# Biases of a vision block set up by VectorE and GpSimd instead of TensorE, half of a normalisation on GpSimd, and x loaded first

**Profiler page.** How to read it: one execution, slowest core, us unless ns; L and a number is a source line. 1 busy time by engine, 2 the same in 40 slices (tenths; PEclk the granted TensorE clock), 3 DMA queues, 4 the chain that set the end, 5 groups by cost and what they waited for, 6 DMA issues and landing times. The chain is left out here.

```text
span 250.6 us, 4229 instructions; the slowest of 8 cores (248.0 to 250.6 us)
## 1 busy us (share of the span) xinstructions
PE 220.9 (88%) x1434; PEld 165.7 (66%) x1434; DVE 184.6 (74%) x405; ACT 153.2 (61%) x350; POOL 126.3 (50%) x160
## 2 busy tenths in 40 slices
PE   0798388586989999999989989999999999999990
PEld 0653246355867887887778866679677767768780
DVE  0718999979999999998989987274447733744485
ACT  2446389959989561200433156697589497887850
POOL 6029385625686596946651889704620570034040
PEclk9999889779999999999999999999999999999998
DMA  5990000000000000000000000000002000101013
GB/s 105 322 374 14 0 5 0 1 0 0 3 0 4 1 0 3 0 0 0 3 0 3 1 0 0 3 0 0 3 1 84 3 0 0 46 0 46 1 67 101
DMA packets 4255, 7.47 MB, mean 30 GB/s; under 512 B 517, under 2 KB 2952, under 8 KB 3978
## 3 DMA queue, kind: packets, MB, share of 16 engines
q1 hardware_dynamic: 4234, 7.21, 8.8%
HBM read 5.11 MB, written 2.10 MB: 29 GB/s over the span
## 5 line engine op out<-in xcount | busy, mean ns | idle before, releaser
L1544 DVE SCALAR_TENSOR_TENSOR e_keys<-psX,g2c,xs 128x512 f16<-128x512 f32 x32 | 23.8, 748 | 23.9 <-ACT xs L821 23.7
L450 PE MATMUL psP<-w1T,xs 128*128 128x512 f16 x128 | 32.9, 379 | 0.0
L337 PE MATMUL psM<-xs,e_keys 128*128 128x256 f32 x128 | 30.4, 384 | 1.7 <-POOL e_keys L1098 1.7
L467 PE MATMUL psM<-w2T,xs 128*128 128x256 f16 x128 | 29.5, 273 | 0.0
L328 PE MATMUL psK<-wqk_hi,xT_hi 128*128 128x256 f16 x96 | 26.7, 278 | 3.2 <-DVE xT_lo L1397 2.9
L467 PE MATMUL psM<-w2T,e_keys 128*128 128x256 f16 x128 | 29.5, 272 | 0.0
L337 PEld LDWEIGHTS psM<-xs,e_keys 128*128 128x128 f32 x128 | 23.3, 190 | 6.4 <-POOL e_keys L1098 3.7
L328 PE MATMUL psK<-wqk_hi,xT_lo 128*128 128x256 f16 x96 | 26.8, 279 | 0.0
L328 PE MATMUL psK<-wqk_lo,xT_hi 128*128 128x256 f16 x96 | 26.7, 279 | 0.0
L821 ACT ACTIVATE xs<-psX,g2c 128x512 f16<-128x512 f32 x32 | 21.7, 683 | 7.0 <-PE psX L457 7.0
L808 ACT ACTIVATE late<-psP,gelu_scale 128x512 f32<-128x512 f32 x32 | 21.8, 683 | 6.4 <-PE psP L451 6.2
(11 more groups left out here) (166 smaller groups left out, 539.2 us busy)
## 6 DMA issues: line engine op xcount, KB each, us to landing
late<-in_w SPq DMA_DIRECT2D x2, 1024.0 KB, 9.4
out<-y SPq DMA_DIRECT2D x6, 256.0 KB, 2.1
xpad<-in_x SPq DMA_DIRECT2D x3, 264.0 KB, 6.5
late<-in_wqk SPq DMA_DIRECT2D x1, 512.0 KB, 6.9
out<-y SPq DMA_DIRECT2D x4, 128.0 KB, 1.8
late<-in_last SPq DMA_DIRECT2D x1, 384.0 KB, 7.9
xpad<-in_x SPq DMA_DIRECT2D x1, 330.0 KB, 6.3
bc<-in_bc SPq DMA_DIRECT2D x2, 128.0 KB, 6.4
```

The source lines that it names most:

```text
L337: ins = mm(psM[0][:, h * D:(h + 1) * D], e_keys[:, a % ER, t, h * P:(h + 1) * P], xs[:, a % XR, t, :], start=(a == 0 and t == 0 and h == 0 ...
L450: mm(ps[:], xa[:, h, t * P:(t + 1) * P], w1T[:, h, n], start=(k == 0 and xa is x2T_hi[m % 2]), stop=False)
L467: ins = mm(psM[t // 2][:, (t % 2) * D:(t % 2 + 1) * D], ga[:, c % HB, t * P:(t + 1) * P], w2T[:, c, :], start=(c == 0 and t % 2 == 0 and g ...
L1544: stt(g_lo[:, c % HB, :], psX[c % 2][:], g2c[:, c:c + 1], g_hi[:, c % HB, :], ALU.mult, ALU.subtract).then_inc(S["glo_done"], 1)
```

**Timings so far.**

| | before |
|---|---|
| time, median of 3 runs | 252.49 us (251.06 to 252.85) |
| profiled execution | 252.29 us, span 250.6 us |
| TensorE busy | 220.9 us (88%) |
| VectorE busy | 184.6 us (74%) |
| ScalarE busy | 153.2 us (61%) |
| GpSimd busy | 126.3 us (50%) |

**Computes.**

```python
h = tok(x)                     # depthwise 3x3 conv + bias, 64->256 projection, GELU, RMS norm
h = h + attn(layernorm(h))     # 16 heads; softmax over the 16 channels of q and of k
h = h + ffn(layernorm(h))

# attention, linear: no n x n matrix
q, k = softmax(x@Wq + bq), softmax(x@Wk + bk)
d_inv = 1 / (q * k.sum(tokens)).sum(-1)
y = (q @ (k.T @ v)) * d_inv + q
return y @ Wo + bo

# FFN 256 -> 1024 -> 256, both weights ternary
h = layer_norm(x, ln1_g, ln1_b) @ ternary(w1).T + b1
h = layer_norm(gelu(h), ln2_g, ln2_b)
return h @ ternary(w2).T + b2
```

**Modification.** The up product's bias is copied by VectorE into the PSUM bank (`preset`) once the GELU has freed it, and the four matmuls add onto it with `start=False`; for that b1 is broadcast to all partitions. The output bias is added on GpSimd to the z that the product is added to (`add_bo`). GpSimd also takes the epsilons of the z norm, two of the four z tiles of a group (`NORM_Z`), the comparisons of the ternary weights (`under`) and the splitting of small vectors. Blocks 2 to 4 of the convolution have four taps on TensorE in place of three. x is the first load, with the columns loaded from ScalarE's queue; 20 matmuls on zeros run ahead of the first, and a GELU is issued early. The orders of all engines are changed with it. The output product's operands are fp32 as they were.

```diff
-PE_TAPS = (0, 9, 3, 3, 3)
+PE_TAPS = (0, 9, 4, 4, 4)
+WARM = 20
+NORM_Z = "AAPP"
...
# loads
-                load(cols[:], cols_in, "cols_in")
                 load_x(0)
                 load(proj[:], proj_in, "proj_in")
-                load(brow[0:1, :], rows_in_, "rows_in")
...
-                for part in (0, 32):
-                    load(bo_bc[part:part + 1, :], bc_in[:, D:2 * D], "bo_in")
+                load(bo_bc, broadcast(1), "bo_in")
                 load(b2_bc, broadcast(2), "b2_in")
-                for part in B1ROWS:
-                    load(b1f[part:part + 1, :], b1_in, "b1_in")
+                load(b1_bc[:], b1_in.to_broadcast([P, HID]), "b1_in")
...
# TensorE
+                def warm_up():
+                    pe.wait_ge(S["zeros_done"], 1)
+                    for _ in range(WARM):
+                        mm(psX[1][:, 0:D], zeros[:, 0:P], zeros[:], start=True, stop=True)
...
-                               start=(u == 0 and h == 0), stop=False, skip_group_check=True)
-                        ins = mm(psK[j][:, u * D:(u + 1) * D], unit_rows[:], out_bias[:], start=False, stop=True, skip_group_check=True)
+                                     start=(u == 0 and h == 0), stop=(h == KH - 1), skip_group_check=True)
...
-                def up(m, s, free, count):
+                def up(m, s):
...
-                    need(pe, S[free], count)
-                    ps = psP[s % 2]
+                    pe.wait_ge(S["preset_done"], 2 * T * m + s + 1)
                     n = slice(half * HALF, (half + 1) * HALF)
...
-                    mm(ps[:], unit_rows[:], b1_rows[:, n], start=False, stop=True).then_inc(S["f1_done"], 1)
+                    ins.then_inc(S["f1_done"], 1)
...
# ScalarE
+                def load_columns():
+                    act.dma_start(cols[:], cols_in).then_inc(S["cols_in"], 16)
+                    act.dma_start(brow[0:1, :], rows_in_).then_inc(S["rows_in"], 16)
+
+                def early_gelu():
+                    act.wait_ge(S["zeros_done"], 1)
+                    fn(early[:], zeros[:, 0:1], ACT.Gelu)
...
# GpSimd
+                def epsilons(a):
+                    pool.wait_ge(S["ssq_done"], 2 * a + 2)
+                    ts(smA[:, a, 0, :], ssq[:, a % 2, :], 1.0 / D, TOK_EPS, ALU.mult, ALU.add)
+                    ts(smA[:, a, 1, :], ssq[:, a % 2, :], LN_EPS / (D * XS * XS), TOK_EPS * LN_EPS / (XS * XS), ALU.mult, ALU.add).then_inc(S["epsA_done"], 1)
...
+                    ts(smA[:, a, 4, :], mvA[:, a % 2, :, 0], -1.0, None, ALU.mult)
...
+                def add_bo(a):
...
+                    part = z_own[:, 2 * a:2 * a + 2, :]
+                    tt(part, part, bo_bc.unsqueeze(1).to_broadcast([P, 2, D]), ALU.add).then_inc(S["hb_done"], 1)
+
+                def under(i):
...
+                    ts(under16[i], (w1n, w2n)[i], tern[:, i, 1:2], -0.5, ALU.mult, ALU.is_lt).then_inc(S["compared"], 1)
+
+                def norm_z(a, t):
...
+                    ts(xs[:, a % XR, t, 0:D - 1], src, smA[:, a, 3, t:t + 1], smA[:, a, 5, t:t + 1], ALU.mult, ALU.add).then_inc(S["xn_pool"], 1)
...
# VectorE
+                def preset(m, s, free, count):
+                    if m == 0:
+                        dve.wait_ge(S["b1_added"], 2)
+                    need(dve, S[free], count)
+                    half = s // T
+                    copy(psP[s % 2][:], b1_bc[:, half * HALF:(half + 1) * HALF]).then_inc(S["preset_done"], 1)
```

More of the change, by code:

```diff
@@ L101, in vit_block @@
         vec16 = sb("vec16", [P, NC, 4], F16)
-        lnb16 = sb("lnb16", [P, KH, 2, P], F16)
+        lnb16 = sb("lnb16", [P, KH, 2], F16)
+        zeros = sb("zeros", [P, D], F16)
+        early = sb("early", [P, 1])
+        vecs = sb("vecs", [P, 2 * NC + KH])
         fold_rows = sb("fold_rows", [4, D])
@@ L204, in conv_ready, with normed @@
                 eng.wait_ge(S["conv_step"], vector_done(b, vector_taps(b) - 1))
+        def normed(eng, a):
+            for k, s in (("A", "xn_act"), ("P", "xn_pool"), ("D", "xn_dve")):
+                need(eng, S[s], NORM_Z.count(k) * a)
         def last_load(pair):
@@ new lines, in _ @@
+                transpose_x2(0, 0, "yT_out", 3)
+                transpose_x2(0, 1, "yT_out", 4)
+                output_product(1, 0, "num_done", 9)
+                attend(2, 1, "shift_done", 24)
+                up(0, 0)
+                up(0, 1)
+                output_product(1, 1, "num_done", 10)
+                up(0, 2)
+                up(0, 3)
+                attend(2, 2, "h2_done", 3)
+                attend(2, 3, "h2_done", 4)
+                transpose_g(0, 0, "x2lo_done", 1)
+                up(0, 4)
@@ new lines, in _ @@
+                transpose_g(0, 1, "x2lo_done", 2)
+                up(0, 5)
+                down(0, 0)
+                transpose_g(0, 2, "glo_done", 1)
+                transpose_g(0, 3, "glo_done", 2)
+                up(0, 6)
+                down(0, 1)
+                transpose_y(2, 0, "glo_done", 3)
+                transpose_y(2, 1, "glo_done", 4)
+                up(0, 7)
+                transpose_x2(1, 0, "yT_out", 5)
+                transpose_x2(1, 1, "yT_out", 6)
+                output_product(2, 0, "num_done", 11)
@@ L605, in _ @@
+                transpose_q(3, 0, "x2lo_done", 3)
+                transpose_q(3, 1, "x2lo_done", 4)
+                output_product(2, 1, "num_done", 12)
+                up(1, 0)
                 attend(3, 0, "h2_done", 5)
+                transpose_g(0, 4, "qT_out", 7)
+                transpose_g(0, 5, "qT_out", 8)
                 attend(3, 1, "h2_done", 6)
[L607 to L610, removed]
@@ L639, in _ @@
+                transpose_x2(2, 0, "glo_done", 11)
+                transpose_x2(2, 1, "glo_done", 10)
+                attend(3, 3, "num_done", 14)
                 down(1, 0)
-                up(1, 7, "g_done", 14)
+                up(1, 7)
                 down(1, 1)
-                transpose_x2(2, 0, "glo_done", 11)
-                transpose_x2(2, 1, "glo_done", 12)
+                down(1, 2)
+                transpose_g(1, 3, "x2lo_done", 6)
+                up(2, 0)
+                transpose_y(3, 0, "x2lo_done", 5)
@@ L644, in _ @@
+                up(2, 1)
+                down(1, 3)
+                up(2, 2)
+                transpose_y(3, 1, "glo_done", 12)
+                up(2, 3)
+                transpose_g(1, 4, "yT_out", 7)
+                transpose_g(1, 5, "yT_out", 8)
                 output_product(3, 0, "num_done", 15)
-                transpose_g(1, 4, "x2lo_done", 5)
+                transpose_g(1, 6, "glo_done", 13)
                 output_product(3, 1, "num_done", 16)
-                up(2, 0, "g_done", 15)
@@ L856, in _ @@
                 take_xT(0, 1)
+                gelu_y(3, 0)
+                gelu_y(3, 1)
+                square_y(3, 0)
+                square_y(3, 1)
                 norm_z(1, 0)
                 norm_z(1, 1)
-                norm_z(1, 2)
-                gelu_y(3, 0)
-                norm_z(1, 3)
-                square_y(3, 0)
-                gelu_y(3, 1)
-                square_y(3, 1)
+                gelu_y(4, 0)
+                gelu_y(4, 1)
+                square_y(4, 0)
+                square_y(4, 1)
                 take_xT(1, 0)
@@ L943, in _ @@
                 take_yT(1, 1)
-                high_b1()
-                take_qT(3, 0)
                 high_x2(0, 0)
                 high_x2(0, 1)
+                exps(11)
                 gelu_g(0, 0)
+                gelu_g(0, 1)
+                square_g(0, 0)
+                gelu_g(0, 2)
+                gelu_g(0, 3)
+                high_g(0, 0)
+                square_g(0, 1)
+                high_g(0, 1)
+                gelu_g(0, 4)
+                gelu_g(0, 5)
+                high_g(0, 2)
@@ L1000, in _ @@
                 square_g(1, 7)
+                high_g(1, 3)
+                gelu_g(2, 0)
+                gelu_g(2, 1)
+                take_yT(3, 0)
+                square_g(2, 0)
+                take_yT(3, 1)
+                gelu_g(2, 2)
                 high_g(1, 4)
-                gelu_g(2, 0)
-                square_g(2, 0)
-                gelu_g(2, 1)
                 square_g(2, 1)
-                gelu_g(2, 2)
+                square_g(2, 2)
                 high_g(1, 5)
                 high_g(1, 6)
-                square_g(2, 2)
@@ L1010, in _ @@
                 gelu_g(2, 3)
+                high_g(1, 7)
+                high_g(2, 0)
                 square_g(2, 3)
                 gelu_g(2, 4)
-                high_g(1, 7)
                 square_g(2, 4)
+                high_g(2, 1)
+                gelu_g(2, 5)
+                high_g(2, 2)
+                high_g(2, 3)
+                gelu_g(2, 6)
+                gelu_g(2, 7)
                 high_x2(3, 0)
+                square_g(2, 5)
                 high_x2(3, 1)
-                gelu_g(2, 5)
@@ L1167, in constants @@
                     step = S["const_step"]
```

(177 more changed lines are left out.)

704 lines of the change are left out of this document (275 added, 429 removed).

**Effect.** New time over old: 1.076, so slower.

The kernel became slower: 271.32 us (median of 4 runs, 271.19 to 272.24) against 252.31 us (251.06 to 252.85), ratio 1.076 with an interval of 1.069 to 1.083. The forecast was 240.5 us.

What follows compares the result with a forecast made beforehand. TensorE's wait for x until 7.5 us and full VectorE from 20 us bound it early, TensorE from 60 to 240 us; 252.5 - 6.3 - 4 - 1.5 = 240.7 us, stated as 240.5, 8 chances in 10 between 235 and 247.

Steps and rivals of the forecast that it cites:

- x first and a relieved VectorE: Before 60 us: VectorE loses some 12 us of work, credited 4 us; x first, early identity and earlier GELU table give 1.5 us.
- GpSimd is half idle but slow: Early part: ScalarE gives 16 normalisations to GpSimd; covered by the 4 us credit that also counts VectorE's relief.
- The bias products: From 60 to 240 us: removing 32 bias and 16 output-bias products takes 8.8 us off TensorE; 6.3 us remain after waits.
- a deduction for waits: Up steps: each waits for ScalarE's GELU and then a VectorE copy; 2.5 us subtracted from 8.8 us.
- The strongest way to the other side: 32 up steps: copies queue behind other VectorE work, TensorE waits about 0.6 us each, 19 us, 257 us; slower over 1%: 0.05.

**Why the prediction was wrong.**

The measured loss has two parts, and the forecast had neither. The main cause is that the two comparisons of the ternary weights were moved to GpSimd, where they took 7.2 and 9.2 us instead of 1.7 us on average. GpSimd was already the engine that scales the keys TensorE waits for. TensorE stood still behind it for 11.6 us in all, against 6.1 us without the comparisons there, and ran at half clock for some 3 us after each of two holes; the kernel lost 9 to 10 us by that, about all that the rest of the change had won. A further 20 us come from TensorE's clock: it fell to 0.81 at about 101 us and was held there to the end of the load. This happens to pairs of neighbouring cores, called held below. With the two comparisons put back on VectorE and nothing else undone the kernel took 241.3 to 242.7 us in the five runs of ten in which every core had its full clock, 4.3% less than before, and 256.9 to 265.2 us in the five others; the whole change took 271.2 to 273.0 us in all of its twelve runs.

When the last product of each stage started, in us from the start of the span:

| | before | change, clock not held | change, clock held | comparisons on VectorE |
|---|---|---|---|---|
| last projection | 72.0 | 66.2 | 65.4 | 65.4 |
| last keys with tokens | 118.6 | 126.2 | 127.2 | 117.4 |
| last down product | 244.5 | 243.0 | 263.5 | 234.2 |
| span of the core | 250.6 | 249.0 | 269.5 | 240.2 |

**x first and a relieved VectorE give 5.5 us early: the gain was there, but was lost again.** The last projection starts 6.6 us earlier; what each of the two gave was not measured apart. By the end of the keys only 1.2 us are left even with the comparisons on VectorE, as TensorE waits 6.1 us for GpSimd there, against 1.7 us before. Moving additions of the output bias from between the keys to behind them won back about 1.7 us.

**GpSimd is half idle but slow, so ScalarE's normalisations can go there, and 4 us are won: the step that failed.** The forecast looked at a mean and named only the normalisations. The two comparisons stood in its sum at nothing, though the diff moves them, and it did not ask what waits behind GpSimd. Between 80 and 120 us GpSimd was busy 27.4 of 40 us before, and 40.0 of 40 after. The two longest single operations of GpSimd were left out of the sum. That the queue's time is the cause, and not the data, is shown by a dummy: two operations of 6.3 us each whose result nobody reads, added to the kernel with the comparisons on VectorE, brought it from 242 to 252.6 us in the one run at full clock. Cutting the comparisons into eight slices, 18.0 us together, left the wait at 11.8 us, so it is the load and not one long operation. The kernel before with only the comparisons moved took 268 to 272 us in its runs without a clock of 0.81, 15 to 19 us more, of which 15 to 17 us are theirs. The Trainium skill (GPSIMD Engine Reference, section "Elementwise — side-by-side cycle accounting") gives 4.5 us against 2.3 us for an addition of 2048 columns, 1.96 times as long on GpSimd. The direction agrees with this trace; the size does not, as this comparison to fp16 took 4.3 and 5.5 times VectorE's mean.

**The bias products are worth 8.8 us of TensorE, and 6.3 us after a deduction for waits: this part came about, if anything larger.** From the last keys to the last down product the time fell from 126 to 117 us at full clock, in the changed kernel's unheld core as in the kernel with the comparisons on VectorE. Putting the TensorE time back as products on zeros cost 6.8 us of these 9.1 us; where the other 2.3 us come from was not shown. VectorE's copies took 0.69 us each, as estimated, and TensorE waited 0.2 us in all for them, so the 2.5 us that were deducted for such waits did not arise there.

**The strongest way to the other side, up steps that wait for the copies, 257 us: did not happen.** TensorE's waits before the up products were 0.2 us. The other side was reached by the scaled keys and the clock.

**The clock was no term of the forecast.** In the profile before, all cores ran at 1.00 from 62 us to the end of the load, and a change of it stood in the sum at nothing, without a reason. In the changed kernel 12 of 12 runs had held pairs, 36 of 48 pairs. With the comparisons on VectorE half of ten runs had, 10 of 40 pairs. A held core takes 20 us more than an unheld one in the same execution. In the changed kernel's two profiles each held core fell to 0.81 some 4 to 7 us after its clock had come back from the half level that followed a hole, the first one on most cores, the second on one pair.

What stays open is the trigger. The share of held pairs is higher with the comparisons on GpSimd on the same chip (24 of 32 against 9 of 24). Yet the kernel before with the comparisons moved, which has such holes, had 4 pairs of 16, and the changed kernel with the comparisons in slices, which has the same waits, 3 of 16. With the dummy holds and with the products on zeros, pairs fell at 60 to 62 us, where TensorE goes from a thin to a full load and no hole was added. The attempt to fill the holes did not fill the first one. That the holes raise the odds fits most of these counts; that they are needed is refuted. A rival stays untested: that the denser load of the rest of the change raises the odds too. The kernel before had 8 held pairs of 100 over three chips, the changed one with the comparisons on VectorE 10 of 40, but from 1 of 16 on one chip to 9 of 24 on another.

**What to carry to other kernels.**

Before work is moved to an idle-looking engine, list what the bounding engine waits for from it, and price every moved task in the stretch where it lands, not on the mean. A change that opens holes of 4 to 5 us in a dense TensorE phase can cost more than the holes, as here 9 to 10 us at full clock for 5.5 us of added waits: look at the granted clock of every core before any other reading, and compare cores of equal clock. Undoing one item of a bundle showed that the rest was worth 10 us; without that run a good change would have been thrown away.

**What the runs showed of the hardware.**

- TensorE has a level of 0.81 that is neither its full nor its half clock. In the changed kernel it lasted from about 101 us to the end of the dense load, some 160 us, and product records of 256 columns grew from 273 to 306 ns. The Trainium skill (TensorE: Matmul & The Clock Gate, section "Part 1: The HAM clock gate") tells of such a limiter, at 13/16 of full clock, for the whole die while the load lasts. The level agrees. The duration agrees in the changed kernel's profiles only: with the dummy holds four cores, and with the products on zeros two, fell at 60 to 62 us and were back at full clock at 221 us, 160 us later, with TensorE still full for 25 us and more. The reach does not agree: here pairs of cores were held, cores 0 and 1 at 0.96 beside cores 2 and 3 at 0.86 in one execution. And eight cores stayed at full clock through 180 us of dense work in the profile of the kernel before.
- The same program can go either way, and the share differs by chip. On one chip 3 of 11 runs of the kernel before had held pairs and took 282 us, 30 us more than the others; on another, none of 7 had.
- A comparison with fp16 output costs GpSimd 3.5 to 4.5 ns a column (7.19 and 9.19 us for 2048; in the kernel before with the comparisons moved both took 7.2 us), while its product of two fp32 tiles took 2.1 ns a column (1.06 us for 512).
